# The expert of each tile, packed six to a word and unpacked by shift and mask on TensorE's sequencer

## What was changed

The table holds 14 words instead of 80 integers; each word is the sum of six experts' numbers, each times a power of 16. VectorE makes the words with a multiply and a sum, ahead of the copy that was there. TensorE's sequencer loads two words before the first tile and from then on one word in every sixth step, one to two words ahead of use; in every step it takes the expert's number from a word by a shift and a mask. The bounds check of the load goes. The powers of 16 are a second half of the constant `iota`.

```diff
-TAB = 80
+PACK = 6
+WORDS = -(-TILES // PACK)
+TAB = PACK * WORDS
...
-        table = sb("table", [1, TAB], I32)
+        table = sb("table", [1, WORDS], I32)
...
+        digits, packed = st[0:1, 1536:1536 + TAB], st[0:1, 1536 + TAB:1536 + TAB + WORDS]
...
-            experts = {}
+            experts, words = {}, {}
+
+            def load_words(first, n):
+                for w in range(first, min(first + n, WORDS)):
+                    words[w] = pe.value_load(table[0:1, w:w + 1])
+
+            def expert(t):
+                return pe.snap((words[t // PACK] >> (4 * (t % PACK))) & (EXPERTS - 1))
+
+            load_words(0, 2)
...
                     if piece is gate_up and s < TILES:
-                        experts[s] = pe.value_load(table[0:1, s:s + 1], min_val=0, max_val=EXPERTS - 1)
+                        experts[s] = expert(s)
+                        if s % PACK == 0:
+                            load_words(s // PACK + 2, 1)
...
             def copy_table():
                 dve.wait_ge(s_tab_pe, 3)
-                nc.vector.tensor_copy(table[:], bank("cv3")[0:1, 128:128 + TAB]).then_inc(s_table, 1)
+                nc.vector.tensor_tensor(digits, bank("cv3")[0:1, 128:128 + TAB], iota_sb[0:1, TAB:2 * TAB], ALU.mult)\
+                    .then_inc(s_tab, 1)
+                dve.wait_ge(s_tab, 8)
+                nc.vector.tensor_reduce(packed, digits.rearrange("p (w n) -> p w n", n=PACK), X, ALU.add).then_inc(s_tab, 1)
+                dve.wait_ge(s_tab, 9)
+                nc.vector.tensor_copy(table[:], packed).then_inc(s_table, 1)
...
-        "iota": np.arange(TAB, dtype=np.float32),
+        "iota": np.concatenate([np.arange(TAB), float(EXPERTS) ** (np.arange(TAB) % PACK)]).astype(np.float32),
```

More of the change, by code:

```diff
@@ L159, in build @@
         ecol_sb = sb("expert_of_pair", [P, 2], F16)
-        iota_sb = sb("iota", [P, TAB])
+        iota_sb = sb("iota", [P, 2 * TAB])
         minus_half = sb("minus_half", [P, 1])
@@ L1325, in mark_tiles @@
                 for n in range(2):
-                    nc.vector.tensor_scalar(onehot[n][:], iota_sb[:], pos[:, n:n + 1], new_f[:, n:n + 1], ALU.is_equal,
+                    nc.vector.tensor_scalar(onehot[n][:], iota_sb[:, 0:TAB], pos[:, n:n + 1], new_f[:, n:n + 1], ALU.is_equal,
                                             ALU.mult).then_inc(s_tab, 1)
```

## The computation

```python
# x: 2048 tokens x 256; topk_idx, topk_w: four experts of each token and their weights
def step(acc, ew):
    w_gu, w_d, cw = ew                          # one expert: 352 x 256, 256 x 176
    h = _silu_mul(x @ w_gu.T, I)                # I = 176
    return (acc + h @ w_d.T * cw[:, None], None)
sparse, _ = jax.lax.scan(step, acc0, (expert_gate_up, expert_down, combine.T))
return (shared + sparse).reshape(orig_shape)
```

## Where the time went without the edit

| | before |
|---|---|
| median of 3 executions | 619.5 us (618.9 to 621.3) |
| profiled execution: its own time | 620.9 us |
| profiled execution: its span | 619.1 us |
| TensorE matmuls, busy | 582.2 us (94%) |
| VectorE, busy | 492.9 us (80%) |
| ScalarE, busy | 415.8 us (67%) |
| GpSimd, busy | 396.7 us (64%) |
| chain that ended last: TensorE | 81% |
| chain that ended last: "issue" | 6% |
| stretch 540 to 580 us: TensorE busy | 39.52 us of 40 |
| stretch 540 to 580 us: VectorE busy | 35.95 us of 40 |
| stretch 540 to 580 us: ScalarE busy | 26.49 us of 40 |
| stretch 540 to 580 us: granted TensorE clock | 1.00 |

### Profiler output for the unedited kernel

One profiled execution on the slowest core, in us unless ns is written; L12 is line 12 of the kernel. 1 busy time (PEld: TensorE's weight loads), 2 busy tenths in 40 slices (PEclk: granted clock), 3 DMA queues, 4 the chain that ended last, 5 costly groups with the idle time before them and its releaser, 6 DMA issues.

```text
span 619.1 us, 18771 instructions
## 1 busy us (share of the span) xinstructions
PE 582.2 (94%) x5883; PEld 457.3 (74%) x5883; DVE 492.9 (80%) x1516; ACT 415.8 (67%) x1060; POOL 396.7 (64%) x439
## 2 busy tenths in 40 slices
PE   7789899999999999999999999978899999999991
PEld 2558779889888897898888888966467667676760
DVE  4558798989979989899878768577567789989883
ACT  4877977877868768878678586432266666666661
POOL 1147868888888878878788878696100456545553
PEclk9999999999999999999999999899899999999996
DMA  7826324334233233153202111012444677877753
GB/s 228 281 78 179 104 87 137 87 104 155 80 128 106 82 123 115 67 158 113 100 2 96 45 44 53 19 35 87 145 120 137 179 222 217 238 220 226 225 164 115
DMA packets 55682, 78.95 MB, mean 128 GB/s; under 512 B 7330, under 2 KB 46370, under 8 KB 55588
## 3 DMA queue, kind: packets, MB, share of 16 engines
q1 hardware_dynamic: 37300, 48.51, 25.9%
q0 software_dynamic: 6912, 18.88, 10.2%
q10 hardware_dynamic: 11376, 10.36, 4.9%
HBM read 44.43 MB, written 33.29 MB: 126 GB/s over the span
## 4 chain that ended last, share of the span: by engine, by line
PE 81%; POOL 6%; issue 6%; ACT 2%; DVE 2%; DMA 1%; POOLq 0%; DVEq 0%; ACTq 0%
PE ps L776 11%; PE ps L660 9%; PE ps L555 7%; PE ps L588 6%; PE ps L486 5%; PE ps L682 5%; PE ps L788 5%; PE ps L799 4%; PE ps L543 4%; PE ps L608 4%; PE ps L592 3%; PE ps L765 3%; PE ps L526 2%; POOL kv_lo L1491 2%; PE ps L516 2%
## 5 line engine op out<-in xcount | busy, mean ns | idle before, releaser
L1491 POOL TENSOR_TENSOR kv_lo<-kv,kv_hi 128x512 f16<-128x512 f32 x64 | 79.6, 1245 | 30.2 <-ACT kv_hi L914 29.9
L1562 POOL DMA_INDIRECT toeplitz_lo<-y_slots,slots x44 | 43.3, 983 | 81.3 <-DMA y_slots<-kv 57.3
L776 PE MATMUL ps<-w_gate_up_hi,toeplitz_hi 128*128 x316 | 83.6, 313 | 0.4 <-DVE toeplitz_hi L1399 0.4
L1530 POOL DMA_INDIRECT x_slots<-x_norm,slots x64 | 69.2, 1080 | 18.8 <-issue 14.4
L1479 POOL TENSOR_TENSOR kv<-ctx_t_sb,v_t 128x512 f32<-128x512 f32 x64 | 69.2, 1091 | 15.9 <-ACT v_t L903 15.8
L883 ACT ACTIVATE probs<-ps,row_neg_max 128x128 f32<-128x128 f32 x256 | 71.8, 393 | 1.1 <-DVE row_neg_max L1091 0.9
L555 PEld LDWEIGHTS ps<-v_ones,probs_t 128*128 128x128 f32 x512 | 62.2, 192 | 2.2
L555 PE MATMUL ps<-v_ones,probs_t 128*128 128x17 f32 x512 | 60.7, 256 | 0.0
L588 PE MATMUL ps<-kv_hi,toeplitz_hi 128*128 128x128 f16 x256 | 56.5, 221 | 3.2 <-POOL kv_lo L1491 1.7
L1000 ACT ACTIVATE toeplitz_hi<-ps 128x256 f16<-128x256 f32 x79 | 30.3, 384 | 43.4 <-ACT stage L1019 17.9
L588 PE MATMUL ps<-kv_lo,toeplitz_hi 128*128 128x128 f16 x256 | 56.3, 220 | 0.0
(11 more groups left out here) (226 smaller groups left out, 2074.8 us busy)
## 6 DMA issues: line engine op xcount, KB each, us to landing
stage<-in_w_units SPq DMA_DIRECT2D x36, 512.0 KB, 3.8
x_slots<-zeros SPq DMA_DIRECT2D x15, 512.0 KB
toeplitz_hi<-x_slots SPq DMA_DIRECT2D x40, 128.0 KB
y_slots<-stage ACTq DMA_DIRECT2D x40, 128.0 KB
y_slots<-kv ACTq DMA_DIRECT2D x39, 128.0 KB
kv_hi<-x_slots SPq DMA_DIRECT2D x20, 128.0 KB
x_slots<-zeros SPq DMA_DIRECT2D x1, 2432.0 KB
kv_lo<-x_slots SPq DMA_DIRECT2D x19, 128.0 KB
```

Of the source, the lines that this page charges most:

```text
L776: last = nc.tensor.matmul(psum[2 + t % 2][:, 0:2 * INTER], bxT[a][t % 2][:, kc, :], egu[b][:, bass.ds(e, 1), kc, :].rearrange("p a n -> p ...
L1491: nc.gpsimd.tensor_tensor(flat(kvh[1][g % 2]), kv[g % 2][:].rearrange("p h j i -> p (h j i)"), flat(kvh[0][g % 2]), ALU.subtract).then_inc ...
L1530: pool.indirect_dma_start(out=xbuf, out_offset=bass.IndirectOffsetOnAxis(ap=slots[:, row, j:j + 1], axis=0), in_=xn[2][row % 2][:], in_off ...
L1562: pool.indirect_dma_start(out=yg[n][j], out_offset=None, in_=ybuf[0:(last_tile(row, j) + 1) * P], in_offset=bass.IndirectOffsetOnAxis(ap=s ...
```

## Expected

TensorE was taken as the second stage's bound. A 0.12 us hole times 79 tiles times 5/6 gives 7.9 us; less about 1 us for VectorE, about 7 us come off 619.5 us: 612.5 us, range 607 to 618.

## Measured

Run time went down by 0.81%.

| | before | after |
|---|---|---|
| median of 10 executions of each | 618.35 us (615.82 to 621.30) | 614.13 us (610.49 to 617.28) |
| ratio after / before, 95% interval | | 0.9919 (0.9893 to 0.9945) |
| profiled execution: its own time / span | 620.9 / 619.1 us | 613.6 / 611.8 us |
| first gate and up matmul to last down matmul | 163.3 us | 156.5 us |
| pace in the middle of that stretch, per tile | 2.04 us | 1.97 us |

The changed kernel is faster by 0.8% (0.55 to 1.07%): 5.0 us by the ratio, 4.2 us by the medians. The forecast was 612.5 us, 7 us less than the 619.5 us known then. The last two rows are worked out from the starts in the two timelines, from the first tile to the last. The two profiled executions lie 7.3 us apart, more than the medians; 6.8 us of that lie in the tile stage. The sums by step that follow are of these two executions.

The account below looks back on a forecast made before the run.

Parts of the forecast that it names:

- the hole: Second stage, TensorE: one gap per tile between the last gate and up matmul and `turn_inner`, 0.16 and 0.09 us in two tiles.
- The size of that hole: Mean gap of 0.12 us ahead of the turn, times 79 tiles times 5/6: 7.9 us to gain.
- the load in five steps of six: Taking the table load (0.30 us, register work behind it 0.15 us) out of these steps should close the hole there.
- The step that failed: Shift and mask on TensorE's sequencer: 0.15 us or a little more, shorter than what matmuls in flight cover, so no cost.
- The share taken off for VectorE: Tiles with a weighted sum on VectorE can shrink little below 1.9 us, so about 1 us comes off the gain.
- The way to the other side: Shift and mask become four register operations of 0.15 us: sequencer 0.15 us longer per tile, near 631 us; chance of slower 0.07.

## Looking back

### Why the prediction was right, and where it erred

The kernel got faster by 4 to 5 us (618.35 to 614.13 us; ratio 0.9919, interval 0.9893 to 0.9945), where 7 us were forecast. The main cause is that the bounds check that came with each table load is gone: with the load kept in every tile and only its check left out, the kernel before took 610.6 us against 618.1 us, ratio 0.9898. The smaller number of loads, for which the packing was made, contributes nothing that can be measured: the packed kernel with a load in every step took 612.1 us, ratio 0.9913. Whether fewer loads with the check kept would have closed the hole too was not run.

**The place of the gain was right.** The prediction took the hole between the gate and up matmuls and the turn of the inner result for the cost, with TensorE's sequencer as its reason. In the trace the mean step there falls from 0.284 to 0.157 us over 78 tiles, and the next step, to the down matmuls, from 0.256 to 0.222 us. That is 9.9 and 2.6 us.

**The size of that hole was too small.** 0.12 us per tile were taken from two tiles; with the second step it was about 0.16, and it closed in every tile, so 12.5 us were to be had instead of 7.9 us for five tiles in six.

**What made the hole was not told apart.** The prediction put it down to the load in five steps of six. Load and check held the sequencer for 0.65 us per tile in the trace of before (median of 79 loads), not the 0.45 us to which their shown durations add up, and the matmuls in flight covered all but about 0.16 us of it. The check's register work, assert and the gaps between them are 0.29 us of that. Without them the remaining 0.36 us are covered (the mean step is 0.159 us with the check alone left out), and it makes no difference whether there is a load in each step or in one of six. The check alone, 0.29 us, is shorter than the load that was covered; so it may well be that either would have done, and that the prediction's way holds in the steps without a load.

**The step that failed is the price of shift and mask.** It was put at 0.15 us or a little more, in the place of the load, where matmuls in flight would cover it. The size was near: two operations at 0.096 us from start to start. The place was wrong. They stand at the first use of the expert's number, behind gate and up's wait for VectorE's split of the tile, where nothing covers them when the split comes last. The mean step from the turn of x to gate and up grew from 0.219 to 0.298 us over the 77 tiles behind the first, 6.1 us. Three of these tiles, with steps of 1.00, 0.91 and 0.62 us, make 1.9 us of that and have, in the main, another cause (see VectorE below); the other 74 make 4.2 us, 0.06 us per tile. So 12.5 us were won and 6.1 us lost; the difference, 6.4 us, is most of the 6.8 us by which the stage got shorter in the traces. With shift and mask moved ahead of that wait the kernel took 609.0 us, ratio 0.9849; with two more masks behind it, 621.5 us, ratio 1.0063.

**That 612.5 us came within 2 us of the measured time is in part luck.** A hole put 4.6 us too small made up for shift and mask, 4.2 us in the trace, that were put at nothing.

Why 0.19 us there cost about 0.06 us per tile is seen in the timeline of the changed kernel over two tiles, all engines:

```profile
520.78 0.32 PE L789 MATMUL ps<-w_gate_up_hi,toeplitz_hi 128*128 x1
...
522.34 0.27 PE L816 MATMUL ps<-w_down_rest,toeplitz_hi 128*128 x1
...
522.65 0.38 ACT L1034 ACTIVATE kv<-ps 128x256 f32<-128x256 f32 x1 [0.16 <-PE ps L816]
...
523.07 0.33 ACTq L1036 DMA_DIRECT2D y_slots<-kv  x1
...
523.49 0.38 ACT L1015 ACTIVATE toeplitz_hi<-ps 128x256 f16<-128x256 f32 x1 [0.46 <-ACT kv L1034]
...
523.91 0.42 DVE L1419 TENSOR_TENSOR toeplitz_hi<-ps,toeplitz_hi 128x256 f16<-128x256 f32 x1
...
524.67 0.32 PE L789 MATMUL ps<-w_gate_up_hi,toeplitz_hi 128*128 x1
```

The chain runs from gate and up through the down matmuls (1.56 us), ScalarE's copy of their result (0.31 us later), the store's issue and ScalarE's copy of a later tile (0.84 us), VectorE's split of it (0.42 us to its start and 0.42 us to its end) to the next gate and up but one (0.34 us, with 0.19 for shift and mask). It takes 3.89 us for two tiles. The stream of matmuls alone, summed from the usual distances in this timeline (5 x 0.11, 0.22, 6 x 0.149, 0.22), needs about 1.88 us per tile, 3.77 us for two. The chain is thus 0.12 us longer than the stream in two tiles, 0.06 us per tile, and without the 0.19 us for shift and mask it would be shorter than the stream.

**The share taken off for VectorE (1 us) had a wrong reason.** The prediction took VectorE as nearly full, 1.80 us of work in 2.03 us per tile (35.95 of 40 us makes 1.82). But moving two register operations took 4 to 5 us off without any change to VectorE's work, and with the check alone left out VectorE did 396 instructions in a stretch in which it did 384 in the changed kernel. What VectorE did cost shows in the three slow tiles. In the two slowest it stood idle in a weighted sum until a gather had landed, and the split for the next gate and up came only behind that sum; in the third the split waited for a late copy on ScalarE. The slowest of the three in the timeline of the changed kernel:

```profile
541.77 0.48 DVE L1448 SCALAR_TENSOR_TENSOR stage<-toeplitz_lo,slot_weight,stage 128x256 f32<-128x256 f32 x1 [0.78 <-DMA toeplitz_lo<-y_slots,slots]
...
542.17 0.42 DVE L1419 TENSOR_TENSOR toeplitz_hi<-ps,toeplitz_hi 128x256 f16<-128x256 f32 x1
...
542.92 0.32 PE L789 MATMUL ps<-w_gate_up_hi,toeplitz_hi 128*128 x1 [0.62 <-DVE toeplitz_hi L1419]
```

The kernel before, with its slower pace, shows in this stage no wait of a weighted sum for a gather, and no step over 0.27 us behind the first tile.

**The way to the other side was the right kind, with the wrong price.** Four register operations of 0.15 us each were said to lead to 631 us. Four operations (shift and three masks) were measured, at 0.096 us each and behind the wait: 621.5 us, slower than before.

What stays open: even with shift and mask moved, the pace in the middle of the stage is 1.93 us per tile, 0.05 above the stream of matmuls, 2.9 us in 60 tiles. In that trace 2.2 of them lie in three tiles, with steps of 1.35, 0.68 and 0.85 us, where VectorE had waited 1.20, 0.53 and 0.63 us for a gather. That earlier gathers would win this time was not tried.

### What to carry to other kernels

Count what a register load carries with it: here its bounds check held the sequencer for 0.29 us on top of the load's 0.36 us. The load alone left no hole behind the matmuls in flight, the two together left about 0.16 us per tile, so taking the check out was enough. Look in the trace where register arithmetic ended up, not where the text computes it: an expression made into instructions at its first use can land behind a wait on the pace-setting chain; asking for it in a register earlier puts it ahead of the wait. When a change takes out several things at once, run each alone before giving the credit to the one it is named for.

### What the runs showed of the hardware

A shift, a mask or an address step on TensorE's sequencer is shown with 0.032 to 0.046 us, but behind the wait for the split the next instruction starts 0.096 us after it. A load of one integer is shown with 0.30 us and holds the sequencer for 0.36 us (median of the 79 loads without a check; the longest 0.65 us). The Trainium skill, page "Perfetto Trace Analysis", section "Sequencer-only Instruction (DRAIN, etc)", says that for such an instruction the profiler reports only the execution, not the fetch and decode before it or the wait; the distance of 0.096 us between starts where 0.036 are shown agrees with that.

How long a stall of the sequencer the matmuls in flight cover is seen in the kernel before without the check, where the load's time varies from step to step. In 69 of the 73 steps in which it held the sequencer for at most 0.47 us, the first matmul of the turn starts 0.15 us behind the last of gate and up, the plain distance. In the three with 0.55, 0.59 and 0.65 us it starts 0.28, 0.26 and 0.31 us behind. With load and check (0.64 us or more in every step of the kernel before) it starts 0.20 us behind or later in all of them.
